# One comparison for eight one-hots, weights in ScalarE's offset, a ring of four states, and a partner mask in place of a node mask

### What is the reference?

```python
msg = jax.nn.relu(x[src] + edge_attr) + EPS
m = jax.ops.segment_max(msg, dst, num_segments=N)
m = jnp.where(jnp.isfinite(m), m, 0.0)
e = jnp.exp(msg - m[dst])
denom = jax.ops.segment_sum(e, dst, num_segments=N)
alpha = e / denom[dst]
agg = jax.ops.segment_sum(alpha * msg, dst, num_segments=N)
out = agg + x
h = out @ W1.T + b1
h = jax.nn.relu(_layer_norm(h, g1, be1))
y = h @ W2.T + b2
result = _layernorm(x + y, axis=-1)
```

### What does the change do?

Eight comparisons per step, each of 128x196 and with the edge's weight multiplied in, become one comparison of 128x196x8 elements; the weight moves into the offset of ScalarE's absolute value, so that the other one-hot holds it. The ids of the columns are kept eight times over for that, and TensorE reads the one-hots with a stride of eight elements. The three states and the quotient lie in a ring of four steps, so that a scan starts from the last column of the step before, and the copies of a last column run in one step of four. The copy of the middle edge's state into snap moves from VectorE to ScalarE. For the two rows of a pair, a third pair of mask rows (odd node, whose edge before is of the node just below) is spread by TensorE into PSUM, and VectorE multiplies it by the quotient in place of a compare and multiply. The rows of a pair then hold zeros where a node has no edges, pairs without edges point to a row of zeros, and the node stage's product with `has` is gone. Several buffers share memory with those of the other stage.

```diff
         mid_odd = sb("mid_odd", [P, 1], I32)
@@ -170,46 +173,51 @@
         x_src = sb("x_src", [P, RE, G, 2, C])
         e_sum = sb("e_sum", [P, RE, G, 2, C])
         same_bc = sb("same_bc", [P, RE, GROUP])
-        state = sb("state", [P, 2, 3, GROUP + 1])
...
+        early_use = row_out[:, :, :, :, :, :].rearrange("p s k h w c -> p (s k h w c)")
+        step_rows = early_use[:, 0:4 * P].rearrange("p (g e) -> p g e", g=4)
...
-        hot_c = sb("hot_c", [P, 2, 2 * G, NC], BF16)
-        one_col = sb("one_col", [P, 1])
+        hot_c = sb("hot_c", [P, 2, NC, 2 * G], BF16)
...
-        code_part = sb("code_part", [P, 3, NB, 2], I32)
-        has = sb("has", [P, NB, 2, 2])
+        code_part = sb("code_part", [P, 2, NB, 2], I32)
+        odd_has = sb("odd_has", [P, NB, 2])
+        some = sb("some", [P, NB, 2])
...
-        agg = sb("agg", [P, 4, G, C])
+        agg = log_d[:, :, :].rearrange("p s n -> p (s n)").rearrange("p (r k c) -> p r k c", r=4, k=G)
...
-        o_sum = sb("o_sum", [P, 4, G, C])
+        o_sum = sb("o_sum", [P, 2, G, C])
...
-        sq = sb("sq", [P, 2, 2, 2 * P])
-        inv = sb("inv", [P, 2, 2, 2 * P])
-        h_n = sb("h_n", [P, 2, 2, 2, P])
-        late = row_out[:, :, :, :, :, :].rearrange("p s k h w c -> p (s k h w c)").rearrange("p (a n k c) -> p a n k c", a=2, n=4, k=G)
-        z = late[:, 0]
+        sq = below[:, :, :].rearrange("p s (r n) -> p s r n", r=2)
+        inv = e_exp[:, :, :].rearrange("p s (r n) -> p s r n", r=2)
+        h_n = e_msg[:, :, :].rearrange("p s (r q n) -> p s r q n", r=2, q=2)
...
+        def now(slot):
+
+            return slice(slot * GROUP + 1, slot * GROUP + GROUP + 1)
+
+        def late(slot):
+
+            return slice(slot * GROUP, slot * GROUP + GROUP)
+
+        def end_of(slot):
+
+            return slice((slot + RE - 1) % RE * GROUP + GROUP, (slot + RE - 1) % RE * GROUP + GROUP + 1)
...
-            sp.wait_ge(masks_made, 2)
-            for q in range(2):
+            sp.wait_ge(zero_set, 1)
+            sp.dma_start(seg_rows[ZERO_ROW:ZERO_ROW + 2, :].rearrange("(a w) c -> a w c", a=1), zero_row[:, :, :]).then_inc(
+                zero_stored, 16)
+            sp.wait_ge(masks_made, 3)
+            for q in range(3):
                 for h in range(2):
                     sp.dma_start(mask_dram[2 * q + h, :].rearrange("(g t e) -> t g e", g=2, e=P),
                                  same_rows[0:TG, q, 2 * h:2 * h + 2, :]).then_inc(masks_out, 16)
-            sp.wait_ge(masks_out, 64)
+            sp.wait_ge(masks_out, 96)
             sp.dma_start(masks[:, :], mask_dram).then_inc(masks_here, 16)
...
+            then(v.tensor_copy(col_ids[:, :, :], col_ramp[:, :].rearrange("p (c n) -> p c n", n=1).broadcast_to((P, NC, 2 * G))))
...
+
+            then(v.tensor_tensor(step_rows[:, :, :], rawf[:, 1], rawf[:, 2], ALU.subtract), last=False)
+            then(v.tensor_scalar(odd_rows[:, :, :], raw[:, 1], 1, None, ALU.bitwise_and))
+            v.scalar_tensor_tensor(same_rows[:, 2], step_rows[:, :, :], 1.0, odd_rows[:, :, :],
+                                   ALU.is_equal, ALU.mult).then_inc(masks_made, 1)
...
+            then(v.tensor_scalar(minus_p[:, :, :], int_a[:, :, :], -1.0, 0.125, ALU.mult, ALU.add))
...
+            then(v.scalar_tensor_tensor(edge_w[:, :, :], int_a[:, :, :], 1.0, new_node[:, :, :], ALU.add, ALU.mult))
+            then(v.scalar_tensor_tensor(minus_p[:, :, :], edge_w[:, :, :], -0.0625, minus_p[:, :, :], ALU.mult, ALU.add))
...
+                v.tensor_scalar(code_part[:, 0], codes[:, :, :], 2, None, ALU.arith_shift_right).then_inc(p_dve, 1)
                 v.tensor_scalar(code_part[:, 1], codes[:, :, :], 1, 1, ALU.arith_shift_right,
                                 ALU.bitwise_and).then_inc(p_dve, 1)
-                dve.wait_ge(p_dve, 4)
-                v.tensor_copy(upto[:, :, :], code_part[:, 2]).then_inc(p_dve, 1)
-                v.tensor_copy(has[:, :, :, :].rearrange("p b q k -> p k b q"), code_part[:, 0:2]).then_inc(p_dve, 1)
+                dve.wait_ge(p_dve, 3)
+                v.tensor_copy(upto[:, :, :], code_part[:, 0]).then_inc(p_dve, 1)
+                v.tensor_copy(odd_has[:, :, :], code_part[:, 1]).then_inc(p_dve, 1)
+                v.tensor_scalar(some[:, :, :], code_part[:, 0], 0.0, None, ALU.is_gt).then_inc(p_dve, 1)
...
+                v.scalar_tensor_tensor(upto[:, :, :], upto[:, :, :], float(-1 - ZERO_ROW), some[:, :, :],
+                                       ALU.add, ALU.mult).then_inc(mid_made, 1)
+                dve.wait_ge(mid_made, 3)
+                v.tensor_scalar(pair_row[:, :, :], upto[:, :, :], float(ZERO_ROW), None, ALU.add).then_inc(p_dve, 1)
...
-                    wait(dve, carried, s.j)
-
-                    wait(dve, drop_made, s.j - 1)
-                    wait(dve, snapped, s.j - 1)
-                    v.tensor_tensor_scan(state[:, s.slot % 2, 0, 1:], same_bc[:, s.slot, :], msg_ps[:, s.slot % 2, :],
-                                         state[:, s.slot % 2, 0, 0:1], ALU.mult, ALU.max).then_inc(maxed, 1)
+
+                    wait(dve, drop_made, s.j - 2)
+                    wait(dve, snapped, s.j - RE + 1)
+                    v.tensor_tensor_scan(state[:, 0, now(s.slot)], same_bc[:, s.slot, :], msg_ps[:, s.slot % 2, :],
+                                         state[:, 0, 0:1] if s.known and s.j == 0 else state[:, 0, end_of(s.slot)],
+                                         ALU.mult, ALU.max).then_inc(maxed, 1)
...
-                    wait(dve, log_made, r.j - 1)
+                    wait(dve, log_made, r.j - RE + 1)
...
-                if s and not (s.known and s.j == NI - 1):
+                if s and s.slot == RE - 1 and not (s.known and s.j == NI - 1):
 
                     dve.wait_ge(maxed, s.j + 1)
-                    wait(dve, drop_made, s.j)
-                    v.tensor_copy(state[:, 1 - s.slot % 2, 0, 0:1], state[:, s.slot % 2, 0, GROUP:GROUP + 1]).then_inc(carried, 1)
+                    v.tensor_copy(state[:, 0, 0:1], state[:, 0, RE * GROUP:]).then_inc(carried, 1)
...
+                    wait(dve, turned_back, q.j - RE + 1)
+                    v.tensor_tensor(quot[:, now(q.slot)], state[:, 2, now(q.slot)], log_d[:, q.slot % 2, :],
+                                    ALU.mult).then_inc(divided, 1)
+
+                    dve.wait_ge(partner_spread, q.j + 1)
+                    dve.wait_ge(divided, q.j + 1)
+                    if q.slot == 0:
+                        wait(dve, quot_carried, q.turn)
+                    v.tensor_tensor(back_ps[:, 0, :], back_ps[:, 0, :], quot[:, late(q.slot)], ALU.mult).then_inc(starts_made, 1)
+                    if q.slot == RE - 1 and not (q.known and q.j == NI - 1):
+                        v.tensor_copy(quot[:, 0:1], quot[:, RE * GROUP:]).then_inc(quot_carried, 1)
+                    first_hold = q.known and q.j == 0
                     wait(dve, turned_back, q.j - 1)
-                    v.tensor_tensor(quot[:, q.slot % 2, 1:], state[:, q.slot % 2, 2, 1:], log_d[:, q.slot % 2, :],
-                                    ALU.mult).then_inc(divided, 1)
-
-                    dve.wait_ge(divided, q.j + 1)
-                    wait(dve, quot_carried, q.j)
-                    wait(dve, rows_made, q.j)
-                    v.scalar_tensor_tensor(back_ps[:, 0, :], same_bc[:, q.slot, :], 0.0, quot[:, q.slot % 2, 0:GROUP],
-                                           ALU.is_equal, ALU.mult).then_inc(starts_made, 1)
-                    if not (q.known and q.j == NI - 1):
-                        v.tensor_copy(quot[:, 1 - q.slot % 2, 0:1], quot[:, q.slot % 2, GROUP:GROUP + 1]).then_inc(quot_carried, 1)
-                    first_hold = q.known and q.j == 0
...
-                if r:
-
-                    dve.wait_ge(a_made, r.j + 1)
-                    dve.wait_ge(d_made, r.j + 1)
-                    v.tensor_copy(snap[C:P, bass.ds(r.j, 1), :].rearrange("p a q -> p (a q)"),
-                                  state[C:P, r.slot % 2, :, bass.ds(column + 1, 1)].rearrange("p q a -> p (q a)")).then_inc(snapped, 1)
...
-                    for k in range(G):
-                        for half in range(2):
-                            ins = v.tensor_scalar(hot_c[:, h.slot % 2, 2 * k + half, :], col_ids[:, :],
-                                                  dst_c[:, bass.ds(h.j * G + k, 1), half],
-                                                  edge_w[:, bass.ds(h.j * G + k, 1), half], ALU.is_equal, ALU.mult)
-                    ins.then_inc(hot_c_made, 1)
-
-            dve.wait_ge(zero_set, 1)
-            pipeline(dve, edges, NI, RE, 3, 2)
+                    v.tensor_tensor(hot_c[:, h.slot % 2], col_ids[:, :, :],
+                                    dst_c[:, bass.ds(h.j * G, G), :].rearrange("p (a k) h -> p a (k h)", a=1).broadcast_to(
+                                        (P, NC, 2 * G)), ALU.is_equal).then_inc(hot_c_made, 1)
+
+            pipeline(dve, edges, NI, RE, 3, 2, back=2 + RE)
...
```

(64 more changed lines are left out.)

52 lines of the change are left out of this document (26 added, 26 removed).

### Where does the old version spend its time?

How to read it: one execution, slowest core, us unless ns; L and a number is a source line. 1 busy time by engine, 2 the same in 40 slices (tenths; PEclk the granted TensorE clock), 3 DMA queues, 4 the chain that set the end, 5 groups by cost and what they waited for, 6 DMA issues and landing times.

```text
span 942.8 us, 15139 instructions
## 1 busy us (share of the span) xinstructions
PE 715.5 (76%) x2965; PEld 434.4 (46%) x2965; DVE 860.3 (91%) x1860; ACT 702.5 (75%) x1521; POOL 586.5 (62%) x601
## 2 busy tenths in 40 slices
PE   1466676677676677667775652999999999999996
PEld 1233343334332333334333321666666666666664
DVE  4899999999999999999999881899999999999997
ACT  0576776667676776767766520999999999999997
POOL 7777777777777777777777004755555555555540
PEclk9977767766768766866668755999999999999998
DMA  6234334433344444433443223333333333333331
GB/s 98 49 78 96 93 91 102 115 91 92 93 110 107 92 96 119 94 91 91 114 104 78 59 58 89 96 110 110 114 109 111 108 113 112 109 109 114 108 98 49
DMA packets 156760, 91.20 MB, mean 97 GB/s; under 512 B 70915, under 2 KB 147324, under 8 KB 156732
## 3 DMA queue, kind: packets, MB, share of 16 engines
q1 hardware_dynamic: 131464, 64.33, 24.1%
q0 software_dynamic: 18880, 25.73, 13.4%
q10 hardware_dynamic: 6392, 0.90, 0.7%
HBM read 52.21 MB, written 38.69 MB: 96 GB/s over the span
## 4 chain that ended last, share of the span: by engine, by line
DVE 29%; ACT 26%; issue 26%; PE 13%; DVEq 3%; DMA 2%; ACTq 1%; SPq 0%; POOL 0%; POOLq 0%
ACT sq L1058 6%; DVE state L704 6%; ACT h_n L1040 6%; ACT inv L1051 6%; DVE hot_c L754 5%; ACT z_sq L1045 3%; DVE hold L729 3%; DVE quot L715 3%; PE psum L891 3%; DVE below L698 3%; PE psum L884 3%; ACT o_t L1063 2%; PE psum L935 2%; PE psum L906 2%; DVE state L670 2%
## 5 line engine op out<-in xcount | busy, mean ns | idle before, releaser
L467 POOL DMA_INDIRECT x_src<-in_x_dram,src_idx x368 | 372.3, 1012 | 112.1 <-issue 111.5
L489 POOL DMA_INDIRECT agg<-seg_rows,pair_row x196 | 185.7, 947 | 156.7 <-DVE o_sum L802 111.5
L1024 ACT ACTIVATE off_p<-node_ids,minus_p 128x128 bf16<-128x128 bf16 x392 | 119.2, 389 | 23.8 <-DVE mid_cnt L574 23.8
L866 PE MATMUL psum<-state,ident 128*128 128x512 f32 x98 | 86.2, 977 | 55.4 <-DVE state L670 55.4
L935 PE MATMUL psum<-sq,mean_w 128*128 128x512 f32 x196 | 110.8, 647 | 10.8 <-ACT sq L1058 4.7
L927 PE MATMUL psum<-w_t,h_n 128*128 128x64 f32 x784 | 108.3, 281 | 1.7 <-ACT h_n L1040 1.7
L754 DVE TENSOR_SCALAR hot_c<-col_ids,dst_c,edge_w 128x196 bf16<-128x196 bf16 x392 | 106.1, 361 | 1.4 <-issue 1.4
L994 ACT ACTIVATE psum<-psum 128x512 f32<-128x512 f32 x49 | 28.5, 582 | 104.7 <-PE psum L870 104.7
L943 PE MATMUL psum<-o_t,w_t 128*128 128x256 f32 x392 | 101.6, 382 | 0.5 <-ACT o_t L1063 0.5
L927 PEld LDWEIGHTS psum<-w_t,h_n 128*128 128x128 f32 x784 | 94.9, 191 | 13.5 <-ACT h_n L1040 1.9
L1015 ACT ACTIVATE row_out<-psum,eps_col 128x1024 f32<-128x1024 f32 x49 | 54.6, 1114 | 61.8 <-PE psum L884 61.8
(11 more groups left out here) (167 smaller groups left out, 1464.2 us busy)
## 6 DMA issues: line engine op xcount, KB each, us to landing
seg_rows<-row_out SPq DMA_DIRECT2D x98, 256.0 KB, 2.9
x_src<-in_x_dram SPq DMA_DIRECT2D x97, 128.0 KB, 2.1
out_dram<-row_out SPq DMA_DIRECT2D x97, 128.0 KB, 1.8
e_sum<-in_edge_attr_dram SPq DMA_DIRECT2D x91, 128.0 KB, 2.5
x_src<-in_x_dram,src_idx POOLq DMA_INDIRECT x368, 2.5
agg<-seg_rows,pair_row POOLq DMA_INDIRECT x196, 2.5
e_sum<-in_edge_attr_dram ACTq DMA_DIRECT2D x6, 128.0 KB, 4.7
x_src<-in_x_dram,src_slot POOLq DMA_INDIRECT x24, 4.0
```

What stands on the lines that cost most here:

```text
L467: nc.gpsimd.indirect_dma_start(out=x_src[:, slot, k, half, :], out_offset=None, in_=x, in_offset=bass.IndirectOffsetOnAxis(ap=which, axis= ...
L489: nc.gpsimd.indirect_dma_start(out=agg[:, j % 4, 2 * q:2 * q + 2, :].rearrange("p k c -> p (k c)"), out_offset=None, in_=seg_rows[0:NO_ROW ...
L1024: ins = a.activation(off_p[:, 2 * k + half, :], node_ids[:, :], ACT.Abs, bias=minus_p[:, bass.ds(h.j * G + k, 1), half])
```

### What were the times without the change?

| what | value |
|---|---|
| time, median of 3 runs | 944.0 us |
| time of the profiled execution | 945.72 us |
| its span | 942.8 us |
| busy: VectorE | 860.3 us (91%) |
| busy: TensorE | 715.5 us (76%) |
| busy: ScalarE | 702.5 us (75%) |
| busy: GpSimd | 586.5 us (62%) |
| the 368 gathers of source rows by index on GpSimd | 372.3 us busy, 112.1 us idle before them |
| edge stage (VectorE's scans) | about 41 to 563 us |
| node stage (VectorE's first to last) | from 582 us to the end |

### Faster or slower?

Change in run time: +11.3%.

The changed kernel takes 1052.18 us (median of four, 1050.85 to 1052.42) and the kernel before 944.81 us in the same comparison: a ratio of 1.1134, with a 95% interval of 1.1108 to 1.1161. The change costs 107 us. The profiled execution of after has a span of 1049.1 us.

What follows compares the result with a forecast made beforehand. VectorE, busy 58 to 59 of 60 us, was taken to bound the edge stage, with GpSimd as second floor. Gains of 12 us (edge stage), 1 us (its tail) and 3 us (node stage) gave 944 - 16 = 928 us, range 914 to 943.

Steps and rivals of the forecast that it cites:

- 12 in the edge stage: Edge stage: a gain counted at 12 us, with 1 us more for its tail.
- The step that failed: Edge stage: eight comparisons, about 2.1 us a step, become one; with small copies this saves 0.6 to 1.4 us a step.
- The estimate for the writer: Edge stage, VectorE: the single comparison that replaces eight was estimated at 1.0 to 1.8 us.
- VectorE's share: Edge stage: VectorE is busy 58 to 59 of 60 us, so at first sight every instruction taken from it counts.
- GpSimd as the floor: Edge stage: back-to-back gathers, 10.5 us a step, let a faster VectorE win back no more than some 19 us.
- The way to the other side: Edge stage: TensorE's chain with the new mask product sets each step, 21 us more, about 961 us; slower had chance 0.12.
- The small terms: Node stage product 3 us gained, snap copy and carries perhaps 0.3 us a step, preparation 1 to 2 us longer.
- the node stage's product: Node stage: VectorE loses a 0.41 us product per step; counted as 3 us, as ScalarE and TensorE are nearly full.
- Three of four copies of a last column: Edge stage, VectorE: dropping these carries, together with the snap copy, gives perhaps another 0.3 us a step.
- Preparation: Preparation grows by 1 to 2 us, largely hidden behind gathers.

### Why was the prediction wrong?

I forecast 928 us, a gain of 16 us of which 12 in the edge stage, with 914 to 943 us as the range, and the kernel took 1052 us.

Some names for what follows. In each pass of the edge loop VectorE runs four scans: the first is the running maximum, the last is called the hold scan. Counting products are TensorE's products of the one-hots. The partner product is the product that the change adds on TensorE to spread the third pair of mask rows.

**The main cause.** In the changed kernel each counting product on TensorE reads the column one-hots with a step of eight bf16 elements, because one comparison writes eight one-hots interleaved. Such a product of 196 columns takes 526 ns in place of 331, and eight in a row 2.96 us in place of 0.84 (higher clock) or 1.51 us (lower). They stand between the hold scan and the transposes that the next first scan needs, so each step waits for them: 160 us of VectorE's idle time before that scan in place of 10. With nothing but the address of this operand changed back to adjacent elements the changed kernel took 957.3 us, 95 of the 107 us less, and that wait fell to 78 us, which VectorE's shorter work leaves; with nothing but that address changed to every eighth element the old kernel took 1021.5 us, 77 us more. (Both altered kernels count other columns than they should, and cut off the row numbers made from the counts.) The Trainium skill has the rule in "SBUF — State Buffer", section "Door 1: The DMA port swizzle", in its note on cachelines: SBUF is read in lines of 16 bytes, full bandwidth needs at least two accesses in a line, and an access that goes to a new line pays. The traces agree: a step of eight bf16 elements is 16 bytes, so each read takes a new line, and the product takes 526 ns in place of 331. The same note names 8 bf16 elements as how far one can stride for free; there the measurement decides, since a step of exactly 8 already pays. No run reads with another step, so from which step on it pays stays open.

**The step that failed.** I said that eight comparisons become one, and that this saves 0.6 to 1.4 us a step together with some small copies. I costed the instruction that writes the interleaved tile and did not cost the one that reads it. The sum had no term for the counting products at all, that is, it put their new step, which the change itself names, at nothing without a reason; the measured term is 77 us in the old kernel and 95 us in the changed one. The estimate for the writer was right: 0.97 us, for an estimate of 1.0 to 1.8 us. The Trainium skill says in "VectorE: DVE Perf Modes", section "What auto-detection actually checks", that an instruction whose tensors are all 16-bit with step one takes a doubled mode. The traces agree: 0.97 us with the columns' ids kept eight times over, 1.79 us in the run whose one-hots lay one after another and whose second operand stood still along the last dimension. The layout that buys this 0.8 us costs 1.5 us a step in the old kernel (4.48 less 3.01 us from the hold scan to the next first scan) and 1.9 us in the changed one (1.67 us there, 4.74 less 3.07, and 0.25 us from that first scan to the next hold scan, 6.75 less 6.50).

**VectorE's share.** I took VectorE, busy 58 to 59 of 60 us, to be what sets the edge stage, with GpSimd as the floor below it. Busy it was, but the chain through TensorE was just as long. From the end of the hold scan to the next first scan the old kernel needed 3.01 us on average, and VectorE's own work there ended 3.01 us after the hold scan. In the changed kernel with adjacent reads that work ended after 1.47 us, so VectorE did get the relief that I forecast, and a little more. The piece still took 3.07 us on average, because TensorE's transposes and counts take that long. So even without the stride the change gained nothing.

**GpSimd as the floor.** It was argued from the old trace that GpSimd, issuing gathers back to back, would cap the gain at about 19 us. It did not come to bear in the changed kernel: there GpSimd waits 107.8 us for VectorE to free buffers. With adjacent reads GpSimd issues back to back again, but VectorE never waits for a gather. The floor came to bear where the comparison was long (1.79 us) and the partner product was left out: VectorE then waits 38.0 us for gathers, which take 1101 ns on average in place of 1012. The Trainium skill says in "SBUF — State Buffer", section "Who interferes with whom", that a VectorE instruction with two SBUF inputs contends with a GpSimd instruction that reads SBUF. The traces agree so far as gathers last longer with such instructions beside them, up to 2.58 us in place of 0.94; the longest ran beside the 1.79 us comparison. How they collide was not isolated.

**The way to the other side.** I named TensorE's chain with the partner product as the strongest way to a loss, at 961 us: 21 us for the product, less 4 us gained elsewhere. The engine was right, but the product was the smaller cause. It does stand on the chain: with it left out the changed kernel took 1019.3 us, 33 us less, though some 11 us of these (49 times 0.23) stand between the hold scan and the first scan, where the transposes of the hold took 0.75 us on average in place of 0.98. With adjacent reads the piece from the first scan to the hold scan is 6.50 us with the product, against 6.24 to 6.27 us in the kernels without it, which over 49 steps is about 12 us. That agrees with the 13 us by which that kernel is slower than the old one, though no run separates it cleanly: with the one-hots one after another, and so the long comparison, the kernel took 962.4 us without the product and 957.3 us with it, as the gathers then set the pace. That the kernel with adjacent reads, at 957.3 us, lies near the 961 us named is partly luck: the product cost 12 us where I had taken 21, and nothing was gained elsewhere.

**The small terms.** I counted 3 us for the node stage's product. It gave 0.4 us (342.0 to 341.6 us from the first to the last sum): ScalarE and TensorE fill that stage, and VectorE waits for ScalarE instead. Three of four copies of a last column went away, which with the copy into snap I had put at 0.3 us a step; from the first scan to the hold scan the old kernel takes 6.26 us and the changed one without the partner product 6.27, so nothing came of them there. (49 steps of up to 1.4 us are 69 us, where I wrote 65; the forecast did not use it.) Preparation did not show either: the first hold scan starts at 61.9 us in the old kernel and at 58.4 us in the changed one with adjacent reads, and at 68.1 us in the changed one, where strided counts stand in the first steps too.

### What carries over to other kernels?

When a change turns a tile's layout to make the writer faster, cost every reader of that tile by the step it then reads with; here a step of 16 bytes on TensorE cost 95 us and the faster write was worth nothing. When a busy engine is relieved, look for the chain through the other engines between the same two of its instructions: if it is as long as the work removed, the time goes into a wait. An experiment that changes one operand's address and nothing else that takes time, and so counts other columns than the kernel should, prices such a read alone; changing the layout as a whole moved the writer and the gathers too.

### What did the runs show of the hardware that was not expected?

- The strided counting products do not follow TensorE's clock. All 392 took 506 to 535 ns, while the same product with adjacent reads took 245 to 373 ns, and four transposes beside them in the same trace 0.66 or about 1.1 us. The mean of one product understates the price, as neighbours overlap: eight in a row take about 2.96 us, so they start some 350 ns apart (an estimate, 2.96 less 0.526 us over seven), where adjacent ones start about 85 or 162 ns apart (0.84 less 0.245 and 1.51 less 0.373 us over seven).
- TensorE was granted less clock while the profile shows it busier: 0.57 on average with 344.89 us busy of 420 (the change), 0.62 with 345.14 us (the old kernel with strided reads), but 0.70 with 301.96 us (the old kernel) and 0.70 with 302.19 us (the change with adjacent reads). The changed kernel without the partner product shows where the clock fell: the four transposes ahead of the strided counts stood at the higher level (about 0.66 us) in 33 of 49 steps, the four behind them at the lower (about 1.0 to 1.1 us) in 48 of 49. In the old kernel 25 of 48 stood at the higher level ahead of the counts and 10 of 48 behind.
- A part of the 95 us so comes from other products that ran at the lower level. From hold to scan the strided reads add 1.67 us a step, of which the counts are 1.54 (2.96 less 1.42 us on average) and the transposes around them 0.10; from scan to hold they add 0.25 us. That gives an estimate of 75 us for the counts themselves and 17 us for the other products.
- VectorE's comparison of 128x196 in bf16 takes 361 ns when it writes adjacent elements and 829 ns on average when it writes every eighth one, and a gather next to eight of them took 3.40 us. The strided counts beside it are not the reason: with them and adjacent writes it took 343 ns. Whether the writes alone are slow or the collision with the gathers makes them so was not tried; no comparison in that run was free of gathers.
